# A two-layer graph network kernel on one core: edge arrays loaded in 96, 15 and 1 partitions ahead of the memsets, table chunks whose inputs are made two ahead, and a last step whose sums are copied by ScalarE and added by the turning matmul

**Trace summary.** How to read it: one execution, slowest core, us unless ns; L and a number is a source line. 1 busy time by engine, 2 the same in 40 slices (tenths; PEclk the granted TensorE clock), 3 DMA queues, 4 the chain that set the end, 5 groups by cost and what they waited for, 6 DMA issues and landing times. The chain is left out here.

```text
span 4736.4 us, 63536 instructions
## 1 busy us (share of the span) xinstructions
PE 3146.4 (66%) x16141; PEld 1881.8 (40%) x16141; DVE 3140.1 (66%) x5194; ACT 1567.6 (33%) x3248; POOL 3231.1 (68%) x3224
## 2 busy tenths in 40 slices
PE   2576777777777777776555655555476767676778
PEld 2344454554455455444343443444232222322222
DVE  4677776767777677775655555554477767676787
ACT  2422232323232232323411211221344545444434
POOL 0277777777777777775377777777676777775546
PEclk6798888988888888897877777777689989889999
DMA  1233333323233332333322222222355545455556
GB/s 53 97 92 97 91 96 91 101 88 99 91 95 94 91 98 91 98 92 88 103 66 72 78 66 71 80 68 66 112 156 143 163 128 163 134 156 140 177 163 191
DMA packets 355160, 502.05 MB, mean 106 GB/s; under 512 B 92987, under 2 KB 214844, under 8 KB 354669
## 3 DMA queue, kind: packets, MB, share of 16 engines
q1 hardware_dynamic: 251549, 394.52, 25.3%
q0 software_dynamic: 100352, 102.96, 10.7%
q10 hardware_dynamic: 2896, 0.59, 0.1%
HBM read 290.63 MB, written 207.16 MB: 105 GB/s over the span
## 5 line engine op out<-in xcount | busy, mean ns | idle before, releaser
L809 POOL DMA_INDIRECT frows<-messages,fidx x2352 | 2280.6, 970 | 847.8 <-issue 669.3
L889 PE MATMUL fps_b<-hot_key,hot_lo 128*128 128x343 f32 x3136 | 1238.6, 504 | 406.4 <-PEq L70 403.7
L948 DVE TENSOR_TENSOR strip<-strip,fps_b 128x343 f32 x1568 | 787.7, 502 | 546.1 <-DVEq L70 521.6
L824 ACT ACTIVATE turned<-fps_t 128x512 f32<-128x512 f32 (+1 forms) x754 | 431.6, 572 | 1742.7 <-ACTq L70 1738.1
L879 PE MATMUL fps_sum<-hot,frows 128*64 128x80 f32 x4704 | 551.5, 302 | 600.1 <-PEq L70 600.1
L1118 POOL DMA_INDIRECT lrows<-messages,lidx x784 | 743.3, 948 | 294.5 <-issue 222.6
L889 PEld LDWEIGHTS fps_b<-hot_key,hot_lo 128*128 128x128 f32 x3136 | 544.8, 207 | 728.3 <-issue 676.3
L879 PEld LDWEIGHTS fps_sum<-hot,frows 128*64 128x64 f32 x4704 | 522.8, 195 | 691.1 <-issue 691.1
L918 DVE TENSOR_SCALAR hot_key<-iota_f,edge 128x343 f32<-128x343 f32 x1574 | 753.2, 479 | 0.1
L1284 ACT ACTIVATE pos<-l_c,coeff 128x896 f32<-128x896 f32 x392 | 394.4, 1006 | 597.6 <-PE l_c L1179 596.8
L1179 PE MATMUL l_c<-unit_t,unit_g 64*128 64x448 f32 x1568 | 437.2, 636 | 133.5 <-DVE acc L1107 72.4
(11 more groups left out here) (183 smaller groups left out, 1880.0 us busy)
## 6 DMA issues: line engine op xcount, KB each, us to landing
adj<-turned SPq DMA_DIRECT2D x696, 256.0 KB
edge<-adj SPq DMA_DIRECT2D x294, 448.0 KB
adj_x<-adj SPq DMA_DIRECT2D x98, 448.0 KB
frows<-messages,fidx POOLq DMA_INDIRECT x2352, 2.4
messages<-msg SPq DMA_DIRECT2D x14, 1120.0 KB, 4.6
lrows<-messages,lidx POOLq DMA_INDIRECT x784
adj<-turned SPq DMA_DIRECT2D x58, 64.0 KB
wh_g<-wh_rows SPq DMA_DIRECT2D x56, 32.0 KB, 1.7
```

What stands on the lines that cost most here:

```text
L809: pool.indirect_dma_start(rows[:, q, k, :], None, tab_l[l].ap(), bass.IndirectOffsetOnAxis(ap=idx[:, q, k:k + 1], axis=0)).then_inc(s_got[ ...
L824: act.activation(turned[j][:, 0:(b - a) * P], ps_t[j][:, 0:(b - a) * P], ACT.Copy).then_inc(s_t_free, 1)
L889: pe.matmul(ps_b[n % KB][:, 0:NT * TWIN], hot_lo[:, s % 2, k, :], hot_key[:, n % KB, :], start=True, stop=True).then_inc(s_b, 1)
L948: dve.tensor_tensor(part, part, ps_b[n % KB][:, 0:NT * TWIN].rearrange("p (h w) -> p h w", w=TWIN), ALU.add).then_inc(v, 1)
```

**Old kernel.**

| what | value |
|---|---|
| median of 3 runs | 4748.81 us (4748.74 to 4754.69) |
| profiled execution, its own time | 4738.92 us |
| its span, first to last instruction | 4736.4 us |
| PE busy | 3146.4 us, 66% |
| DVE busy | 3140.1 us, 66% |
| POOL busy | 3231.1 us, 68% |
| ACT busy | 1567.6 us, 33% |
| mean granted TensorE clock | 0.844 of full |

**Computes.**

```
h   = feat[src] @ W[etype]                       # 5 edge types
att = sigmoid(leaky_relu(sum(h @ (Al + Ar)))) * edge_weight
out = segment_sum(h * att, dst)                  # layer 0: elu; layer 1: + feat @ Wres + bres
x   = layernorm(x + out)
Wh  = x @ W + b
sim = cosine(Wh[src], Wh[dst])
base = edge_weight * softplus(deg . edge_weight_n2) * (src != dst)
prop = segment_sum(base * (c0 * relu(sim) - c1 * relu(-sim)) * Wh[dst], src)
x   = layernorm(x + scale * (prop + c2 * Wh))
```

**Modification.** Three parts.

**Start.** SP issues the load of `x` and, for each of the five arrays, a load of the first 96 rows without waiting for the memsets, which touch rows 96 to 111 only. Then it waits for the memsets and issues the last tile of `x`, and for each array a load of rows 96 to 110 (15 partitions) and of the last row (1 partition). The array order changes. DVE waits for 15 loads instead of 10.

**Table stages.** `chunks` is replaced on DVE and ACT by `two_ahead`: both first inputs are made ahead of everything, and the input of chunk c + 2 is made inside the work on chunk c, after `lk` on DVE and after the sigmoid or Exp on ACT (in layer 1 DVE's closing addition comes after the messages). The loop now covers four chunks and three are written out; before, it covered six and one was written out.

**Last step.** For the last 14 visits the finished bank is copied by ACT into `rest_t`, a place in the gather buffer `lrows`, instead of being moved by DVE. The visits alternate between the banks `ps_o` and `ps_sum`. The turning matmul of a chunk takes the old sums and the new ones as two matmuls into the same result (for the last chunk only the new ones exist).

```diff
+TAILROW = ROWS - 16
+        def two_ahead(eng, work):
+            with eng.Fori(0, (NCH - 3) // 2) as i:
+                for q in range(2):
+                    work(2 * i + q, q, 2 * i + (q + 2))
+            for c in range(NCH - 3, NCH):
+                work(c, c % 2, c + 2 if c + 2 < NCH else None)
@@ start, SP
+                sp.dma_start(x_sb[:, 0:NT - 1, :], ...).then_inc(s_x, 16)
+                for dst, src in arrays:
+                    sp.dma_start(dst[0:TAILROW, :], src[0:TAILROW * ROWLEN]...).then_inc(s_rows, 16)
                 sp.wait_ge(s_pad, 6)
-                sp.dma_start(x_sb[:, 0:NT - 1, :], ...).then_inc(s_x, 16)
                 sp.dma_start(x_sb[0:LAST, NT - 1, :], ...).then_inc(s_x, 16)
-                    sp.dma_start(dst[0:FULLROWS, :], src[0:FULLROWS * ROWLEN]...).then_inc(s_rows, 16)
+                for dst, src in arrays:
+                    sp.dma_start(dst[TAILROW:FULLROWS, :], src[TAILROW * ROWLEN:FULLROWS * ROWLEN]...).then_inc(s_rows, 16)
                     sp.dma_start(dst[FULLROWS:ROWS, 0:TAIL], ...).then_inc(s_rows, 16)
@@ start, DVE
-                dve.wait_ge(s_rows, 160)
+                dve.wait_ge(s_rows, 240)
@@ table stages, DVE and ACT
-                    def messages(i, q):
+                    def messages(i, q, later):
                         take(dve, s_prod)
                         dve.scalar_tensor_tensor(lk[q][:, :, :], att, SLOPE, att, ALU.mult, ALU.max).then_inc(s_lk, 1)
+                        if later is not None:
+                            inputs(later, q)
                         take(dve, s_att)
...
                         last.then_inc(s_msg, 1)
+                        if later is not None:
+                            inputs_end(q)
-                    chunks(dve, inputs, messages)
+                    for q in range(2):
+                        inputs(q, q)
+                    for q in range(2):
+                        inputs_end(q)
+                    two_ahead(dve, messages)
...
-                    chunks(act, inputs, products)
+                    two_ahead(act, products)
@@ last step
+                def bank(k):
+                    return ps_sum if k >= free_from and (k - free_from) % 2 == 1 else ps_o
+                def rest_of(b):
+                    return rest_t[:, b % 8 * SB:(b % 8 + 1) * SB]
@@ PE, product
-                        if u == lo and k >= 1:
-                            pe.wait_ge(s_o_free, k)
+                        if u == lo:
+                            if k == free_from + 1:
+                                pe.wait_ge(s_add, n_rows)
+                            for j in range(k - 1, -1, -1):
+                                if bank(j) is bank(k):
+                                    emptied(pe, j)
+                                    break
@@ PE, turn
-                            pe.wait_ge(s_o_free, first_visit + 2 * c + 2)
+                            emptied(pe, first_visit + 2 * c + 1)
+                            if c < NCH - 1:
+                                pe.wait_ge(s_o_free, first_visit)
...
+                                if c < NCH - 1:
+                                    pe.matmul(ps_h[...], out_t[...], eye2[:, :], start=True, stop=False)
+                                at = c % 4 * CH * P + j * P
+                                last = pe.matmul(ps_h[...], rest_t[:, at:at + P], eye2[:, :], start=(c == NCH - 1), stop=True)
@@ ACT
+                            for k, (b, lo, hi) in enumerate(visits):
+                                if u == hi + LAG + 1 and k >= first_visit:
+                                    act.wait_ge(s_prod, hi + 1)
...
+                                    act.activation(rest_of(b), bank(k)[:, 0:SB], ACT.Copy).then_inc(s_rest, 1)
@@ DVE
-                                if u == hi + LAG + 1:
+                                if u == hi + LAG + 1 and k < first_visit:
                                     kept(k)
```

More of the change, by code:

```diff
@@ L287, in link @@
                     dve.wait_ge(v, nv[0])
-                tail_row = ROWS - 16
                 dve.memset(x_sb[:, NT - 1, :], 0.0).then_inc(s_pad, 1)
[L291 to L295, removed]
+                dve.memset(raw_s[TAILROW:ROWS, :], PAD_SRC).then_inc(s_pad, 1)
+                dve.memset(raw_d[TAILROW:ROWS, :], PAD_DST).then_inc(s_pad, 1)
+                dve.memset(raw_t[TAILROW:ROWS, :], 0).then_inc(s_pad, 1)
+                dve.memset(row[TAILROW:ROWS, A_W, :], 0.0).then_inc(s_pad, 1)
+                dve.memset(row[TAILROW:ROWS, A_BASE, :], 0.0).then_inc(s_pad, 1)
                 for w in (w0, w1, w2):
@@ L509, in inputs, with products @@
                             act.activation(low[q][:, :], low[q][:, :], ACT.Exp).then_inc(s_exp, 1)
-                    def products(i, q):
+                    def products(i, q, later):
                         take(act, s_prod_free)
@@ L1065, in last_rows @@
                 out_t = sums_t
+                rest_t = rows[:, :, :, :].rearrange("p q k f -> p (q k f)")
                 ps_sum = psum("l_sum", [P, 512], s4)
@@ L1071, in last_rows @@
                 ps_iota = psum("l_iota", [P, 512], s4)
+                free_from = min(k for k, (b, lo, hi) in enumerate(visits) if lo >= alone)
                 def ls(name):
@@ L1077, in last_rows @@
                 s_hot, s_wm, s_agg, s_add, s_iota = (ls(n) for n in ("hot", "wm", "agg", "add", "iota"))
-                s_c, s_pos, s_blend, s_prod, s_o_free = (ls(n) for n in ("c", "pos", "blend", "prod", "o_free"))
+                s_c, s_pos, s_blend, s_prod, s_o_free, s_rest = (ls(n) for n in ("c", "pos", "blend", "prod", "o_free", "rest"))
                 s_con = [ls(f"con{k}") for k in range(2)]
@@ L1260, in _ @@
                             for j in range(CH):
-                                last = pe.matmul(ps_h[:, j * F:(j + 1) * F], out_t[:, (c * CH + j) * P:(c * CH + j + 1) * P], eye2[:, :], start=True, stop=True)
+                                if c < NCH - 1:
+                                    pe.matmul(ps_h[:, j * F:(j + 1) * F], out_t[:, (c * CH + j) * P:(c * CH + j + 1) * P], eye2[:, :], start=True, stop=False)
+                                at = c % 4 * CH * P + j * P
+                                last = pe.matmul(ps_h[:, j * F:(j + 1) * F], rest_t[:, at:at + P], eye2[:, :], start=(c == NCH - 1), stop=True)
                             last.then_inc(s_oback, 1)
@@ L1344, in kept @@
                             dve.wait_ge(s_o_free, again[k][-1] + 1)
-                            dve.tensor_tensor(part, part, ps_o[:, 0:SB], ALU.add).then_inc(s_o_free, 1)
+                            dve.tensor_tensor(part, part, bank(k)[:, 0:SB], ALU.add).then_inc(s_o_free, 1)
                         else:
-                            dve.tensor_copy(part, ps_o[:, 0:SB]).then_inc(s_o_free, 1)
+                            dve.tensor_copy(part, bank(k)[:, 0:SB]).then_inc(s_o_free, 1)
                     def weights(r):
@@ L1469, in _ @@
                     link(dve.scalar_tensor_tensor(flags[0:1, 1:2], ps_h[0:1, 0:1], 1.0, flags[0:1, 0:1], ALU.mult, ALU.add))
-                    dve.wait_ge(s_o_free, len(visits))
+                    dve.wait_ge(s_o_free, first_visit)
         def turn_in():
```

22 lines of the change are left out of this document (17 added, 5 removed).

**After the run.** Faster: a run takes 1.4% less time than it did.

| | before | after |
|---|---|---|
| median (lowest to highest), us | 4748.77 (4742.87 to 4754.69), 4 runs | 4679.12 (4675.26 to 4682.80), 4 runs |
| ratio after / before | | 0.9856, 95% interval 0.9842 to 0.9870 |
| profiled execution: time, span | 4738.92, 4736.4 | 4682.80, 4679.8 |

The kernel is 1.4% faster, 69.7 us by the medians, where 83 were forecast: 4679 against 4666, inside the range (4650 to 4692). The two profiled executions are only 56.6 us apart in span.

What follows compares the result with a forecast made beforehand. No engine was busy beyond about two thirds, so gains must come from three places of waiting: start 47, first table stage 9, second 16, last step 11, sum 83 us. From the median 4748.81 this gives 4666 us, range 4650 to 4692.

Steps and rivals of the forecast that it cites:

- The start: Loads before DVE's first edge operation: DVE starts at 25 instead of 72 us, gain 47 us, bounds 27 and 50.
- that is 8.4 to 9.6 us; I take 9: Start: five wide loads of 96 rows, 3.44 MB, on sixteen engines at 358 to 411 GB/s, done at 22.6 us.
- on 15 engines the narrow ones take 1.4 us: Start: the 15-partition loads spread over 15 engines take 1.4 us, plus 1 us for landing.
- the rival of the narrow loads: Start: 15 partitions go to one engine or SP's 13 issues bind; +20 us, 4686, chance 0.12.
- The slack of 4 us: Start: ScalarE's softplus is done at 48 us, DVE needs it at 52, 27.1 us after its own start.
- 6.3 us. That holds for five periods: Second table stage: chunk period falls from 9.44 to 6.3 us in five periods, 15.7 us gained, taken as 16.
- six of the 12 are hidden: Last step: six of PE's 12 visit-end waits precede a turn where PE idles anyway; 7.0 of 17.0 us return.
- The doubled turn: Last step: twice the turning matmuls, 1.78 us more six times, covered by DVE's result work; uncovered it would cost 10.7.
- Table stages with another bound: Rival, table stages: PE's banks or the low clock bind, only the table load is saved; +24 us, 4690, chance 0.06.
- Waits that return elsewhere: Rival, last step: DVE's cycle of results is the bound and the doubled turn shows; +10 us, 4676, chance 0.06.
- TensorE at the low clock in the last step: Rival: alternating banks and longer turns leave TensorE at the low clock, making the kernel slower, up to 4851; chance 0.03.
- `first` as the tail of everything: Rival, start: tiny pieces of `first` are the tail, the start stays and 36 us remain; 4713, chance 0.01.

Runs made afterwards that it cites:

- edges_first: The changed kernel with all edge loads and `first` issued ahead of `x`, and ScalarE's softplus ahead of its copies of `x`; 4680.11 us.
- table_only: The kernel before with only the table-stage part of the change, inputs made two chunks ahead; 4737.55 us, ratio to before 0.9977.
- warm: The changed kernel with PE running unread matmuls into an unused bank in the second table stage, 4 before the first chunk and 2 after each; 4671.80 us.
- last_only: The kernel before with only the last-step part of the change; 4733.64 us, ratio to before 0.9965.
- no_table: The changed kernel without the table-stage part, so start and last step alone; 4695.87 us, ratio to before 0.9890.
- two_queues: start2 plus the matmuls of warm, two of five wide loads issued from ScalarE's queue and bias loads after its first exponentials; 4659.39 us.
- start2: edges_first with `deg` and `cin` loaded ahead of the weights, and DVE's weight sums moved behind its first edge operations; 4668.01 us.

**Why the prediction was right in sign and 13 us too low.**

**The start, the step that failed.** The forecast had 47 us; the trace gives 34.6. The mechanism was right (96 rows go over sixteen engines, the windows show share 1.03), and two terms were mis-sized. First, "that is 8.4 to 9.6 us; I take 9" for the wide loads at 358 to 411 GB/s. It is not that sixteen engines cannot load so fast, for the adjacency comes in at 392 in the trace of the kernel before. But these loads do not: they run at 189 to 221, and up to 29 us the queues move some 5.6 MB (`x`, weights, wide loads) instead of being done at 22.6: 6 us. The nearest row was a full load at the same place and from the same kind of source, `x` at 217 GB/s in the earlier trace rows, and I had explained that number by its pieces of 256 bytes. Why the loads of the start are held at this rate stays open. Second, "on 15 engines the narrow ones take 1.4 us" with 1 us of landing. From 29 us on the windows show 83 GB/s at a share of 0.77, and the last load, issued at 24.32, releases DVE at 37.36: 8 us instead of 2.4, again 6 too few. Whether the 15-row loads, the one-row loads or the 4-byte pieces of `first` set this tail was not separated. This is the rival of the narrow loads in a mild form (6 us, not 20).

The Trainium skill (DMA: Bandwidth & Descriptors, "Why a DMA increments its semaphore by 16 and not by 1") holds with its rule for the number of engines: shares of 0.19 for 111 rows, 0.32 for 95 and 1.03 for 96 are 3, 5 and 16. Its 358 GB/s a core ("Where 436 GB/s comes from") was not reached by any load of this start, 246 at most over a window of 6 us, and was passed by the adjacency's loads, 392 over 3 us; there the measurements decide.

*The slack of 4 us* for ScalarE's softplus held: it ended at 55.0, DVE needed it at 37.36 + 27.1 = 64.5. DVE's own earlier work, which ended at 18.02 before and was allowed "some 3 us" more, ended at 27.25; under the actual 37.36 this cost nothing. At the forecast 25 it would have bound, and in edges_first it did, at once.

**First table stage**: forecast 9, measured 9.2, with chunks of 7.10 and 5.81 us as worked out.

**Second table stage**: forecast 16, measured 10.3 in after (8.5 in table_only). The step "6.3 us. That holds for five periods" failed: three periods are 6.3, two 7.78 and 7.46, which is 2.6 us more. And the last, which I had left as it was, takes 7.40 instead of 4.56 (its matmuls, too, now begin after an idle time), 2.8 more. 15.7 - 2.6 - 2.8 = 10.3. The cause is shown by warm: with PE kept busy the clock stays up, the five are 6.30, the last is 6.01, and the stage gets 5.4 us shorter, 1.3 of it before the first messages. I had counted a low clock as a rival for the last step only. Being two chunks ahead makes PE's work come in pairs with idle time between, and the lowered clock took back a third of the gain.

**Last step**: forecast 11, measured 13.3 (last_only); between the start of the last step and the end of the span 13.0 us lie between the two profiled executions. Waits that leave PE are what pays: the gain stays when ScalarE empties one bank and when DVE empties two, and what the two have in common is that the waits are gone. That six of the 12 are hidden was not tested by itself; 13 us lie between the 11 with six hidden and the 18 with none. The doubled turn is hidden, as the idle time of 3.46 us after it shows. That DVE is relieved of the drains, and that there are two banks, is not needed both.

**The parts and the whole.** 34.6 + 9.2 + 10.3 + 13.3 = 67.4 us by the stages, against 69.7 by the medians. Gather stage 0, left alone by every kernel here, lasted 2047 to 2060 us in the profiled executions, and that of the kernel before was among the shortest (2047). This is why spans differ by only 56.6: by the traces 34.6 + 9.2 + 10.3 + 13.0 = 67.1 us, less 9.3 in the first gather stage and 1.2 in the second. The forecast's own sum is too high by 12 us in the start and 6 in the second table stage and too low by 2 in the last step. What stays open is why the medians of table_only and no_table show 8 and 6 us less than their stages say. An effect of when the gather stage begins cannot be told from scatter with these runs.

**The rivals.** Table stages with another bound: in the second stage yes, by 6 us and not 24. Waits that return elsewhere: no. TensorE at the low clock in the last step: no, the mean clock is 0.95 there from 4376 to 4680 us in an execution that gains. `first` as the tail of everything: not in the sense meant, but it is the releaser of DVE in after and in two_queues. Of the signs of being wrong that the prediction named, two showed in part: a share of 0.77 from 29 to 35 us, and periods of 7.78 and 7.46 us beside those of 6.3.

**What to carry to other kernels.**

Price a transfer by the row that is nearest in every respect: the same direction, number of engines, kind of source and place in the program. Here the rate of three engines did not multiply to sixteen, and the low rate of a full load close by was the better guide than the high one of a store. When large rows are put ahead, look at each small load on another queue; here they landed with the large ones. When a relay is loosened so that TensorE works in longer bursts, look at the idle time between bursts and at the clock behind it; matmuls into an unused bank can be cheaper than the wait. Where a change applies two remedies to one wait, test each alone before keeping both.

**What was new of the hardware.**

- Loads of 7168-byte rows: 26 GB/s an engine with three engines and with five (78 and 131 GB/s in all), but 14 with sixteen (221, with two queues 246). The limit is shared, and a second queue does not lift it (one queue 227 and 239, two 232 and 246 in the same windows). It does not hold for all loads: those of the adjacency reached 392 over 3 us. What it is was not found.
- Small loads beside large ones: 0.59 MB of weights landed before 15.30 us with `x` (256-byte pieces) ahead in the other queue, and before 29.97 with rows of 7168 bytes there, at 8.31 in the kernel before, where nothing large was loading. The tiny `cin`, issued by 2.22 us as one of the first loads of its queue, landed only before 14.99 in start2.
- After 3.07 us of idle time the 28 matmul instructions of two chunks took 11.11 us at a granted clock of 0.77 over the stretch; with the idle time filled by other matmuls, 14 of them took 4.81 us at a clock of 1.00. Such an idle time does not always lower the clock: in the second table stage of the kernel before, 14 took 6.51 us after 2.88 and after 3.21 us of idle time, and 4.81 after 2.62 and after 2.93.
